# Second attention of a four-stage layer: two halves of the array's rows for the scores, and VectorE's side work on other heads

**Trace summary.** The page is one execution under the profiler, slowest core; times in us unless marked ns, Lnnn a source line. Parts: engine busy times, 40 slices in busy tenths (PEclk is TensorE's granted clock), DMA queues, the critical chain, the costliest instruction groups (busy, mean ns, idle before and its releaser), DMA issues. The chain is left out here.

```text
span 2540.8 us, 57578 instructions
## 1 busy us (share of the span) xinstructions
PE 2248.3 (88%) x16717; PEld 1540.1 (61%) x16717; DVE 1947.5 (77%) x4482; ACT 1566.2 (62%) x4232; POOL 1181.7 (47%) x2147
## 2 busy tenths in 40 slices
PE   2999999999999999998979669999999999957675
PEld 1777777777777777776646345555555555535454
DVE  6777878778777777775645468888888888669997
ACT  2666666666667666663323258788878887734443
POOL 1444444444444444446611345555655565235665
PEclk9999999999999999998989879999999999988988
DMA  7200000000000000000122100000000000000000
GB/s 222 83 1 0 0 0 0 0 0 0 0 0 0 0 0 0 0 1 30 49 72 73 45 5 8 6 6 4 6 6 6 4 6 5 1 3 15 14 14 21
DMA packets 49546, 44.87 MB, mean 18 GB/s; under 512 B 6528, under 2 KB 40512, under 8 KB 49472
## 3 DMA queue, kind: packets, MB, share of 16 engines
q1 hardware_dynamic: 42256, 29.65, 4.0%
q0 software_dynamic: 6016, 13.64, 1.8%
q10 hardware_dynamic: 1200, 0.67, 0.1%
HBM read 24.02 MB, written 19.92 MB: 17 GB/s over the span
## 5 line engine op out<-in xcount | busy, mean ns | idle before, releaser
L487 POOL TENSOR_TENSOR a_probs<-a_probs,a_rden 128x256 f32<-128x256 f32 (+1 forms) x512 | 413.0, 828 | 617.1 <-DVE a_rden L527 617.1
L449 ACT ACTIVATE a_probs<-a_masked,a_nmax 128x128 f32<-128x128 f32 (+1 forms) x1024 | 451.8, 447 | 4.3 <-DVE a_nmax L521 1.3
L1623 DVE TENSOR_REDUCE q_nmax<-ps 128x2 f32<-128x512 f32 x512 | 346.1, 688 | 66.0 <-PE ps L1232 63.8
L516 DVE TENSOR_TENSOR a_masked<-ps,a_mask 128x768 f32<-128x768 f32 x256 | 245.2, 958 | 144.3 <-PE ps L364 142.8
L435 ACT ACTIVATE a_qkT<-ps 128x512 f32<-128x512 f32 x256 | 151.9, 593 | 310.0 <-PE ps L354 310.0
L1386 ACT ACTIVATE gate_up<-ps 128x512 f32<-128x512 f32 x512 | 297.5, 606 | 52.4 <-PE ps L1257 44.4
L521 DVE TENSOR_REDUCE a_nmax<-a_masked 128x2 f32<-128x256 f32 (+1 forms) x512 | 259.2, 548 | 8.9
L364 PE MATMUL ps<-a_qkT 64*128 64x128 f32 (+1 forms) x2048 | 237.1, 350 | 3.5 <-ACT a_qkT L435 1.4
L1232 PE MATMUL ps<-pool_a 128*128 128x256 bf16 x1024 | 199.7, 278 | 44.4 <-DVE q_nmax L1623 34.9
L374 PE MATMUL ps<-ident,a_probs 128*128 128x128 f32 x1536 | 209.8, 273 | 1.0 <-POOL a_probs L487 0.9
L374 PEld LDWEIGHTS ps<-ident,a_probs 128*128 128x128 f32 x1536 | 183.6, 141 | 27.7 <-POOL a_probs L487 2.3
(11 more groups left out here) (270 smaller groups left out, 4758.6 us busy)
## 6 DMA issues: line engine op xcount, KB each, us to landing
sorted_x<-pool_a SPq DMA_DIRECT2D x5, 1024.0 KB, 9.8
e_x<-sorted_x SPq DMA_DIRECT2D x80, 64.0 KB, 1.7
sorted_y<-e_y POOLq DMA_DIRECT2D x40, 128.0 KB, 2.2
gate_up<-in_gate_up SPq DMA_DIRECT2D x1, 4096.0 KB, 13.9
out<-f_o SPq DMA_DIRECT2D x32, 128.0 KB, 1.8
sorted_x<-b_rows,slot POOLq DMA_INDIRECT x64
sorted_x<-pool_a SPq DMA_DIRECT2D x16, 64.0 KB, 1.5
q_y_rows<-sorted_y,q_at POOLq DMA_INDIRECT x64, 2.5
```

The source lines that it names most:

```text
L449: e = act.activation(probs[:, c % 2, g, part], masked[:, c % 2, g, part], ACT.Exp, bias=nmax[:, c % 2, w, g:g + 1], accum_out=den[:, c % 2 ...
L487: g.tensor_tensor(part, part, spread(rden[:, c % 2, w, :], (w + 1) * P), ALU.mult).then_inc(p_ok, 1)
L516: v.tensor_tensor(masked[:, c % 2], b_s[:, :, 0:COLS], across(row, 2), ALU.add).then_inc(masked_ok, 1)
L1623: v.tensor_reduce(nmax[:, :, h], b_rows[h % 2].rearrange("p (w t) -> p w t", w=WIN), AX.X, ALU.max, negate=True).then_inc(max_ok, 1)
```

**Timings so far.**

- time, median of 3 runs: 2540.77 us (2540.68 to 2541.34)
- profiled execution: 2542.81 us, span 2540.8 us
- mean granted clock of TensorE: 0.961 of full speed
- PE, DVE, ACT busy over the span: 88%, 77%, 62%
- PE, DVE, ACT busy from 1800 to 1900 us (second attention): 93.30, 85.12, 80.93 us of 100
- PE idle before the row scores for the reductions (L1232 for L1623), 1600 to 2000 us: 17.3 us

**Task.**

```python
# x: 32 sequences of 256 rows, 128 channels; NUM_HEADS = 16, so a head has 8 channels
qkv = (x @ qkv_w.T).reshape(B, N, 3, H, Dh)
q, k, v = (qkv[:, :, 0], qkv[:, :, 1], qkv[:, :, 2])
q = _rmsnorm(q, q_norm_w)
k = _rmsnorm(k, k_norm_w)
attn = jnp.einsum('bnhd,bmhd->bhnm', q * scale, k)
attn = jax.nn.softmax(attn, axis=-1)
out = jnp.einsum('bhnm,bmhd->bnhd', attn, v).reshape(B, N, C)
return out @ proj_w.T + proj_b
...
x = _layernorm(x + _L1_attn_ref(x, ...), axis=-1)
```

**Patch.** Queries of two heads now stand together, as keys do, in one buffer half as large, with no zeros; the memsets of these buffers go, and VectorE copies all 128 rows of a stack at once: two copies a sequence instead of four, each of the same number of columns. A score product uses only the 64 rows of its head. In step h the row product of head h alternates with the column product of head h^1 (1, 0, 3, 2, ...), so that neighbours use different halves of rows; both kinds wait ahead of the first product. The subtraction of the maxima is a product on 64 rows as well, and GpSimd writes the maxima's parts into both halves of their tile. Exponentials follow the order of the heads h^1. Projection and squares stand after head 1 instead of 2, the sum of squares after 2 instead of 3 (the rest of that group stays at 3), statistics and moments of the incoming rows after 4 and 5 instead of 1 and 2, their layernorm after 10 instead of 9, and statistics and moments of the output after 11 and 12 instead of 10 and 11. Left out of the diff below are changed counts of semaphores.

```diff
@@ -1125,8 +1125,8 @@
         stack_rows = [k[:].rearrange("p w h s e -> p (w h) s e") for k in stack]
 
         free = m.pool_a[:].rearrange("p t d -> p (t d)").bitcast(BF16)
-        Q_COLS, K_COLS = HEADS * SEQ, PAIRS * SEQ
-        qT = [free[:, p * Q_COLS:(p + 1) * Q_COLS].rearrange("p (j r t) -> p j r t", r=2, t=SEQ) for p in range(2)]
+        Q_COLS, K_COLS = PAIRS * SEQ, PAIRS * SEQ
+        qT = [free[:, p * Q_COLS:(p + 1) * Q_COLS].rearrange("p (j t) -> p j t", t=SEQ) for p in range(2)]
         kT = [free[:, 2 * Q_COLS + p * K_COLS:2 * Q_COLS + (p + 1) * K_COLS].rearrange("p (j t) -> p j t", t=SEQ) for p in range(2)]
         GROUPS, GROUP_ROWS, SLOTS = HEADS // 4, 32, 8
         scratch = m.scratch.rearrange("p t d -> p (t d)")
@@ -1164,7 +1164,7 @@
         ss_ok, qk_rs_ok, chain_r = sem("ss_ok"), sem("qk_rs_ok"), sem("chain_r")
         MAX_STEPS, NORM_STEPS = 4, 4
         TURN_AT = 15
-        STATS_AT, NORM_AT = 1, 9
+        STATS_AT, NORM_AT = 4, 10
 
         def over_seqs(eng, step):
 
@@ -1223,15 +1223,16 @@
                                                  m.ident_b[:])
                         k.then_inc(stack_ps, 1)
 
-                def rows(b, p, b16, h):
+                def rows_may_start(b, b16, h):
                     if h % 8 == 0:
-                        pe.wait_ge(turned_v, times(pe, b, 4) + (2 + h // 4))
+                        pe.wait_ge(turned_v, times(pe, b, 2) + (1 + h // 8))
                         pe.wait_ge(turned_a, times(pe, b, 2) + (1 + h // 8))
                     wait(pe, max_ok, b16 + (h - 1))
-                    for w in range(WIN):
-                        k = pe.matmul(b_rows[h % 2][:, w * SEQ:(w + 1) * SEQ], qT[p][:, h // 2, h % 2, w * P:(w + 1) * P], kT[p][:, h // 2, :],
-                                      start=True, stop=True)
-                    k.then_inc(s_ps, 1)
+
+                def rows(p, h, w):
+                    r = slice(h % 2 * STACK, (h % 2 + 1) * STACK)
+                    return pe.matmul(b_rows[h % 2][:, w * SEQ:(w + 1) * SEQ], qT[p][r, h // 2, w * P:(w + 1) * P], kT[p][r, h // 2, :],
+                                     start=True, stop=True)
 
                 def turn_max(b, half):
                     pe.wait_ge(parts_ok, times(pe, b, 2) + (half + 1))
@@ -1245,17 +1246,21 @@
                         k = pe.transpose(b_maxT[:, w * P:(w + 1) * P], max_parts[:, half, w].rearrange("p r h -> p (r h)"), m.ident_b[:])
                     k.then_inc(maxT_ps, 1)
 
-                def columns(b, p, b16, h):
-                    if h % HALF == 0:
-                        pe.wait_ge(maxT_ok, times(pe, b, 2) + (1 + h // HALF))
-                    if h >= 2:
-                        pe.wait_ge(p_ok, b16 + (h - 1))
-                    out = b_cols[h % 2]
-                    for w in range(WIN):
-                        pe.matmul(out[:, w * SEQ:(w + 1) * SEQ], kT[p][:, h // 2, w * P:(w + 1) * P], qT[p][:, h // 2, h % 2, :],
-                                  start=(w == 0), stop=False, skip_group_check=True)
-                    pe.matmul(out.rearrange("p (w t) -> p w t", w=WIN), m.pick[:, h % HALF, :], across(maxT[:, h // HALF, :], WIN),
-                              start=False, stop=True, skip_group_check=True).then_inc(st_ps, 1)
+                def columns_may_start(b, b16, i):
+                    if i % HALF == 0:
+                        pe.wait_ge(maxT_ok, times(pe, b, 2) + (1 + i // HALF))
+                    if i >= 2:
+                        pe.wait_ge(p_ok, b16 + (i - 1))
+
+                def columns(p, h, w):
+                    r = slice(h % 2 * STACK, (h % 2 + 1) * STACK)
+                    pe.matmul(b_cols[h % 2][:, w * SEQ:(w + 1) * SEQ], kT[p][r, h // 2, w * P:(w + 1) * P], qT[p][r, h // 2, :],
+                              start=(w == 0), stop=False, skip_group_check=True)
+
+                def less_max(h):
+                    r = slice(h % 2 * STACK, (h % 2 + 1) * STACK)
+                    pe.matmul(b_cols[h % 2].rearrange("p (w t) -> p w t", w=WIN), m.pick[r, h % HALF, :],
+                              across(maxT[r, h // HALF, :], WIN), start=False, stop=True, skip_group_check=True).then_inc(st_ps, 1)
 
                 def weigh(b, p, g):
                     if g == 0:
@@ -1295,9 +1300,18 @@
                     b16 = times(pe, b, HEADS)
                     for h in range(HEADS):
                         if with_rows:
-                            rows(b + 1, 1 - p, b16 + HEADS, h)
+                            rows_may_start(b + 1, b16 + HEADS, h)
                         if with_columns:
-                            columns(b, p, b16, h)
+                            columns_may_start(b, b16, h)
+                        for w in range(WIN):
+                            if with_rows:
+                                k = rows(1 - p, h, w)
+                            if with_columns:
+                                columns(p, h ^ 1, w)
+                        if with_rows:
+                            k.then_inc(s_ps, 1)
+                        if with_columns:
+                            less_max(h ^ 1)
 
                         if with_out and h == 0:
                             turn_sums(b - 1, GROUPS - 1)
@@ -1307,7 +1321,7 @@
                             turn_sums(b, h // 4 - 1)
                         if with_rows and h == 0:
                             turn_stacks(b + 1, 1)
-                        if with_parts and h == 2:
+                        if with_parts and h == 1:
                             project(b + 2)
                         if with_x and h == 12:
                             turn_x(b + 3)
@@ -1383,7 +1397,7 @@
                             act.wait_ge(st_ps, b16 + (h + 1))
                             if h % 4 == 0:
                                 wait(act, sums_ps, times(act, b, GROUPS) + (h // 4 - 1))
-                            act.activation(pT[:, h % SLOTS].rearrange("p w t -> p (w t)"), b_cols[h % 2], ACT.Exp).then_inc(p_ok, 1)
+                            act.activation(pT[:, (h ^ 1) % SLOTS].rearrange("p w t -> p (w t)"), b_cols[(h ^ 1) % 2], ACT.Exp).then_inc(p_ok, 1)
                             if h >= 4 and h % 4 == 1:
                                 keep_sums(b, h // 4 - 1)
                         if with_columns and h == 3:
@@ -1430,7 +1444,7 @@
                         if k % 2 == 0:
                             if k:
                                 g.sem_inc(gate_in, 1)
-                            g.tensor_copy(parts[:, :, k // 2, :], left).then_inc(parts_ok if k == MAX_STEPS else chain_m, 1)
+                            g.tensor_copy(parts[:, :, k // 2::8, :], left.unsqueeze(2).broadcast_to([P, WIN, 2, HALF])).then_inc(parts_ok if k == MAX_STEPS else chain_m, 1)
                         else:
                             g.tensor_tensor(rest[:], left, parts[:, :, k // 2, :], ALU.subtract).then_inc(chain_m, 1)
 
@@ -1527,8 +1541,6 @@
             @block.vector
             def _(v):
                 for p in range(2):
-                    v.memset(qT[p], 0.0)
-                for p in range(2):
                     v.memset(v1[:, p, :, :, HEAD1:GROUP_ROWS], 0.0).then_inc(set_ok, 1)
                 v.wait_ge(set_ok, 2)
                 for p in range(2):
@@ -1574,12 +1586,11 @@
                     src = normed[1][:].rearrange("p (h e) -> p h e", e=HEAD1)
                     v.tensor_tensor(src, src, stack_rows[1][:, :, part, :], ALU.subtract).then_inc(k_rest_ok, 1)
 
-                def keep_stack(b, p, half, r):
+                def keep_stack(b, p, half):
 
                     v.wait_ge(stack_ps, times(v, b, 4) + (2 * half + 1))
-                    own = slice(r * STACK, (r + 1) * STACK)
-                    v.tensor_copy(qT[p][own, 4 * half:4 * half + 4, r, :],
-                                  b_stack[0].bitcast(BF16)[own, :].rearrange("p (j t) -> p j t", t=SEQ)).then_inc(turned_v, 1)
+                    v.tensor_copy(qT[p][:, 4 * half:4 * half + 4, :],
+                                  b_stack[0].bitcast(BF16).rearrange("p (j t) -> p j t", t=SEQ)).then_inc(turned_v, 1)
 
                 def invert(b, g):
                     v.wait_ge(sumsT_ps, times(v, b, GROUPS) + (g + 1))
@@ -1626,11 +1637,9 @@
                         if with_out and h == 0:
                             invert(b - 1, GROUPS - 1)
                         if with_rows and h == 0:
-                            keep_stack(b + 1, 1 - p, 1, 0)
+                            keep_stack(b + 1, 1 - p, 1)
                         if with_out and h == 0:
                             divide(b - 1, GROUPS - 1)
-                        if with_rows and h == 0:
-                            keep_stack(b + 1, 1 - p, 1, 1)
                         if with_columns and h in (7, 11, 15):
                             invert(b, h // 4 - 1)
                         if with_x and h == STATS_AT:
@@ -1640,9 +1649,10 @@
                         if with_x and h == NORM_AT:
```

(14 more changed lines are left out.)

**Forecast.** Three nearly equal engines handing on delays, with ScalarE's 18.8 us as floor, were to set the period: 1.7 us on about 32 sequences, 54 us, with zeroing and shorter gaps 58 us in all, giving 2483 us, range 2455 to 2513.

**Outcome.** The edit cost 2.2% of the run time.

The changed kernel takes 2597.43 us (2596.35 to 2598.84, 4 runs) against 2540.72 us of the kernel before in the same comparison: a ratio of 1.0224, 95% interval 1.0212 to 1.0237, so 56.7 us slower. Its profiled execution has a span of 2596.2 us.

What follows compares the result with a forecast made beforehand.

Steps and rivals of the forecast that it cites:

- What bounds the stage: Second attention: PE, DVE and ACT nearly equally full, none binding alone; a sequence falls from 23.1 to 21.4 us, 54 us saved.
- ScalarE's 18.8 us: Second attention: ScalarE's busy time per sequence, unchanged, becomes the floor; at 93% looseness it would give 20.2 us, 21.4 taken.
- The spread of VectorE's other work shortens gaps: Second attention: spreading VectorE's other work shortens gaps before the row scores; with the zeroing it brings 54 to 58 us.
- The halves overlap: Score products in the second attention: row and column products run side by side, up to 0.2 us per head leaving PE.
- the 3 us forecast: TensorE in the second attention: about 3 us of work per sequence leaves, from row and column products side by side.
- Two copies fewer, no zeroing: VectorE drops two of four 0.69 us query copies, 1.4 us per sequence; zeroing saves a few microseconds at the stage's start.
- The way to the other side: Score products: halves don't overlap and the joint wait costs more than the copies give back; about 2570 us, slower 0.04.
- joint wait: Each head waits for VectorE and ScalarE before its first product, holding row products back 0.15 us at some 500 heads.

**Why the prediction was wrong.**

I had forecast 2483 us, from 2455 to 2513; the change made the kernel 56.7 us slower, 2597.43 us. The main cause: the period of this stage is a serial loop in which the scores have little share. Side work moved into that loop made it 1.48 us longer a sequence, and with less work on TensorE its clock fell to half for stretches, which cost some 0.4 us a sequence more; together about the 1.87 us measured (23.15 to 25.02).

- *What bounds the stage (the step that failed).* I read 93, 85 and 81% busy as three engines that pass their delays to each other, kept the ratio of busy time to period, and let ScalarE's 18.8 us become the floor: 21.4 us a sequence, 54 us saved. Of that term nothing came: the period rose to 25.0 us. In fact one serial loop sets the period: projection, squares, sum, Newton steps on GpSimd, normalising, three parts of the stacks, two rounds of turning and copying, and then the same banks take the next projection. It takes 23.1 us in the kernel before, and each step begins as the one ahead ends or directly behind other work of a busy engine. Products that are quicker off this loop can't shorten it. Shown by a run: with a Newton step of GpSimd (55% busy) left out of the changed kernel with its side work at the old places, 2579.45 became 2524.96 us. For the kernel before it is read from the trace; no run shortened the loop there. The Trainium skill, page "Perfetto Trace Analysis", section "Identifying the Most-Contended Engine", says to optimize the engine with the highest occupancy first, and to judge TensorE by its weight loads rather than by the busy time of its matmuls. Here TensorE was busiest by matmuls (93%, weight loads 59%) and VectorE next (85%); the change took work from both and the kernel became 56.7 us slower, while less work on GpSimd, the least busy, gave 54.5 us, and the measurement decides.
- *The spread of VectorE's other work shortens gaps.* Moving statistics, layernorm, projection and sum of squares to other heads lengthened the loop instead, by 0.68 us (a row reduction between the sum of squares and what follows it) and 0.80 us (the incoming layernorm one head later, for which GpSimd waits ahead of a subtraction in the loop). With all of it back at its old heads both steps had their old length, and the kernel took 2579.45 us, 18.0 us less; the half clock took back the rest, 0.9 us a sequence. The projection one head sooner gains nothing, since it waits for the copy that frees its banks in either place.
- *What I had not thought of: the clock.* The granted clock was 1.00 from 1600 to 2000 us before and 0.90 to 0.95 after, by stretches of 100 us. TensorE reaches its waits sooner, stands idle (1.88 us behind the Newton steps with the side work at its old places), and then runs at 1.2 instead of 2.4 GHz for some 3 or some 7 us of a sequence (0.93 or 0.86 over its length). One step of the loop hangs on TensorE's own pace: ScalarE has the third part of the stacks behind sums that TensorE makes. It takes 1.63 to 1.65 us in every sequence at full clock, before and after, 2.06 us on average in the changed kernel, and 2.95 us with the side work back, which is 1.32 of the 1.34 us by which the period was still longer (24.49 against 23.15 us). With every row product issued twice, more work and a clock at 1.00 in three sequences of four, the time fell from 2579.45 to 2565.02 us; at full clock a sequence took 23.4 us, at 0.87 it took 25.35. The Trainium skill, page "TensorE: Matmul & The Clock Gate", section "What's actually happening", gives the clock two states, half and full, set by how busy the array has recently been; the trace agrees on the states, as stretches of one microsecond show 0.50 and 1.00 with values between only where the clock changes.
- *The halves overlap (right).* Two pairs of products take 0.23 us to the start of the next product instead of 0.45 us; 2.7 us of busy time left TensorE per sequence, close to the 3 us forecast.
- *Two copies fewer, no zeroing (right, and worth little).* The copies went from four to two at 0.689 us each, and two memsets of 1.76 us went from the start. The first row reduction comes at 1472.00 instead of 1474.56 us. VectorE's busy time fell from 19.6 to 17.7 us and the period did not follow, since VectorE had not set it.
- *The way to the other side.* I had named halves that don't overlap and a joint wait that holds row products back. Neither is it: the halves overlap, and with the joint wait alone put into the kernel before it took 2540.75 us, ratio 1.0003 (0.9993 to 1.0013).

So the measured outcome has a main cause in two parts, with one root. The root is that the period is a loop of 23.1 us in which the scores have little share. Onto it the change put 1.48 us of side work, and by emptying TensorE it brought the half clock, which is worth 0 to 0.8 us of a sequence in the loop as the changed kernel stands, 0.43 us on average, and 1.32 us once the side work is back. The parts don't simply add: with the side work moved away, the half clock costs more. Three things stay open. One is why, with the row products repeated, one sequence in four still loses the clock. Another is whether the order 1, 0, 3, 2 of the column products costs something by itself, which wasn't tried alone; no step of the loop that it could lengthen is longer at full clock but the one to the sum of squares, by 0.10 us. And no run moved the side work alone in the kernel before, so its price there is not shown.

**What to carry to other kernels.**

Before speeding up the fullest engine of a software pipeline, look for a buffer that is handed from one iteration to the next and follow the chain between two uses of it, step by step from the timeline. The sum of the steps is always the period; what counts is whether every step begins as the one ahead ends, or directly behind other work of an engine without a gap. If so, only the steps of that chain and the work between them count, whatever the busy shares say. Move nothing between two steps of it, not even work of 0.7 us, and look at the in-order neighbours on the other engines as well. Where products get quicker and the period doesn't, expect gaps on TensorE, compare sequences of one kernel at full and at half clock step by step, and read its granted clock microsecond by microsecond: half clock can then take back more than was gained.

**What the runs showed of the hardware that I had not expected.**

A single gap of 1.88 us in a stage where TensorE was otherwise 84% busy stood ahead of some 7 us at clock 0.50 (side work at its old places), and from 1600 to 2000 us every sequence of that kernel had such a stretch, shorter or longer. Work that changes no value, each row product issued twice, made the kernel 14.4 us faster. And the cost of the half clock differs with where it falls: a sequence at 0.87 lost 2.0 us with repeated row products (25.35 against 23.4), while one of the changed kernel lost 0.8 us (25.44 against 24.62). The step from the second to the third part of the stacks lay wholly at half clock in both, and grew by 1.6 us in the one and by 0.8 us in the other; why isn't shown.
